# Group 2 of the attention normalised as features by queries, x squared and rounded in quarters, the first block's masks on VectorE

**Trace summary.** The page is one execution under the profiler, slowest core; times in us unless marked ns, Lnnn a source line. Parts: engine busy times, 40 slices in busy tenths (PEclk is TensorE's granted clock), DMA queues, the critical chain, the costliest instruction groups (busy, mean ns, idle before and its releaser), DMA issues.

```text
span 1826.3 us, 45622 instructions
## 1 busy us (share of the span) xinstructions
PE 1734.5 (95%) x19151; PEld 920.2 (50%) x19153; DVE 1364.6 (75%) x3691; ACT 858.7 (47%) x1020; POOL 453.4 (25%) x427
## 2 busy tenths in 40 slices
PE   7799999899999999999999999999999999999898
PEld 3344555445555545555455455554555455554454
DVE  8886688766888588865888768876688858887233
ACT  3566222873238622575316842287323862248421
POOL 6313120341114321142201512034110432113100
PEclk9999999999999999999999999999999999999899
DMA  7522541225412442215232163032541235202000
GB/s 203 145 74 50 127 105 36 61 50 127 105 36 68 93 111 70 70 35 132 72 82 73 27 162 93 25 84 50 127 105 36 63 79 128 73 29 53 7 1 24
DMA packets 71933, 141.17 MB, mean 77 GB/s; under 512 B 17392, under 2 KB 36464, under 8 KB 65776
## 3 DMA queue, kind: packets, MB, share of 16 engines
q1 hardware_dynamic: 71728, 138.25, 30.6%
HBM read 73.99 MB, written 57.41 MB: 72 GB/s over the span
## 4 chain that ended last, share of the span: by engine, by line
PE 71%; DVE 10%; ACT 9%; issue 6%; DMA 2%; POOL 1%; SPq 1%; POOLq 0%; DVEq 0%; ACTq 0%
PE psum L663 22%; PE psum L633 19%; PE psum L745 9%; ACT region L926 7%; PE psum L649 6%; PE psum L622 6%; DVE mx L1406 3%; PE psum L585 3%; PE psum L553 3%; PE psum L839 2%; PE psum L537 2%; DVE attn L1401 2%; DMA k_st<-scratch 1%; ACT v_all L890 1%; DVE rope_buf L1214 1%
## 5 line engine op out<-in xcount | busy, mean ns | idle before, releaser
L926 ACT ACTIVATE region<-psum 128x1024 f32<-128x1024 f32 x576 | 555.0, 1029 | 209.5 <-PE psum L663 209.1
L633 PE MATMUL psum<-region,w 128*128 128x512 f16 x2048 | 519.8, 378 | 0.0
L1401 DVE CUSTOM_DVE_ANT_0 attn<-psum,tri_sb 128x512 bf16<-128x512 f32 (+3 forms) x896 | 408.6, 486 | 95.8 <-PE psum L663 94.9
L663 PE MATMUL psum<-k_st,q_st 96*32 96x512 bf16 (+11 forms) x3766 | 452.3, 331 | 27.1 <-DVE mx L1406 11.2
L1406 DVE TENSOR_REDUCE mx<-psum 128x1 f32<-128x512 f32 (+3 forms) x640 | 402.0, 645 | 60.6 <-PE psum L663 54.8
L919 ACT ACTIVATE region<-psum 128x512 f16<-128x512 f32 x256 | 152.8, 597 | 548.7 <-PE psum L633 442.5
L663 PE MATMUL psum<-q_st,k_st 99*32 99x512 bf16 (+4 forms) x5976 | 333.6, 328 | 26.8 <-ACT region L926 19.2
L1081 POOL TENSOR_SCALAR_AFFINE_SELECT region<-region 128x512 f32<-128x512 f32 x256 | 170.3, 685 | 615.8 <-ACT region L926 615.3
L745 PE MATMUL psum<-region,v_all 128*32 128x256 f32 (+3 forms) x4096 | 321.1, 410 | 0.4 <-ACT region L926 0.4
L633 PEld LDWEIGHTS psum<-region,w 128*128 128x128 f16 x2048 | 195.1, 97 | 213.6
L663 PEld LDWEIGHTS psum<-k_st,q_st 96*32 96x32 bf16 (+3 forms) x3768 | 154.7, 96 | 243.4 <-DVE mx L1406 74.8
(11 more groups left out here) (149 smaller groups left out, 1431.5 us busy)
## 6 DMA issues: line engine op xcount, KB each, us to landing
scratch<-parts SPq DMA_DIRECT2D x62, 384.0 KB, 4.5
q_st<-scratch SPq DMA_DIRECT2D x31, 768.0 KB, 7.1
k_st<-scratch SPq DMA_DIRECT2D x31, 768.0 KB, 8.4
scratch<-parts SPq DMA_DIRECT2D x62, 256.0 KB, 4.6
x_res<-in_x SPq DMA_DIRECT2D x8, 1024.0 KB, 11.2
out<-y SPq DMA_DIRECT2D x16, 512.0 KB, 3.0
scratch<-parts SPq DMA_DIRECT2D x62, 128.0 KB, 4.5
region<-in_xt SPq DMA_DIRECT2D x7, 1024.0 KB, 5.0
```

The lines of the kernel that those rows point to most:

```text
L633: mm = pe.matmul(psum[:, q, :], w1[:, c, o * P:(o + 1) * P], a[:, c, :], start=(c == 0 and i == 0), stop=(c == 7 and i == 1), skip_group_c ...
L663: mm = pe.matmul(psum[i:i + columns[0], bank, col:col + n], weights[..., at + i:at + i + columns[0]], moving, start=start, stop=stop, skip ...
L926: act.activation(probs[:, U % RING, 2 * h:2 * h + 2, :], psum[:, 2 * h:2 * h + 2, :], ACT.Exp, scale=SCALE).then_inc(exp_done, 1)
L1401: op = dve.tensor_tensor_reduce(dump[:, bank % 4, col:col + end - a], psum[:, bank, col:col + end - a], tri_sb[:, BANK - end + a:BANK], 1. ...
```

**Old kernel.**

| what | value |
|---|---|
| time, median of three (lowest to highest) | 1823.54 us (1823.4 to 1825.81) |
| profiled execution | 1828.04 us, span 1826.3 us |
| TensorE matmuls busy | 1734.5 us (95%) |
| VectorE busy | 1364.6 us (75%) |
| ScalarE busy | 858.7 us (47%) |
| GpSimd busy | 453.4 us (25%) |
| chain that ended last, share of TensorE / VectorE / ScalarE | 71% / 10% / 9% |
| 60 to 165 us (first block's attention): TensorE's waits for the maxima on VectorE | 3.0 us |
| the same stretch: its waits for a DMA of the maxima into q_st | 2.7 us |
| the same stretch: its waits for the exponentials | 0.3 us |

**Reference program.**

```python
q, k = _rope(x @ wq), _rope(x @ wk)          # 16 heads of 16 features
scores = jnp.einsum('hbqd,hbkd->hbqk', q, k) * scale
scores = jnp.where(causal, scores, -jnp.inf)
attn = jax.nn.softmax(scores, axis=-1)
o = jnp.einsum('hbqk,hbkd->hbqd', attn, v)
x = _layernorm(x + o.reshape(b, s, D_V) @ wo)
h = jax.nn.relu(s0 * conn(k0, jnp.concatenate([x, -x], -1))) * 2
h = jax.nn.relu(s1 * conn(k1, h)) * 2
x = _layernorm(x + s2 * conn(k2, h))         # conn: weights +1 or -1
```

**Modification.** Group 2 joins groups 0 and 1: its sums are loaded, inverted, spread and multiplied in by GpSimd, and its result is packed into the lower half of what becomes the second operand of the output projection. Only group 3 is transposed and normalised by VectorE. The spread inverses lie in the first half of x1, the buffer of the first norm, instead of rope's `turned`, and the second operand lies in `o_t` instead of `region`. Three waits for `normed` fall away with that. The squares of x are taken in four instructions of 512 columns over four units, and the high part of x in four instead of two, both later than before; the sum over the partitions is four matmuls instead of one. In the first block, groups 1 to 3 have their mask added by VectorE's masked reduction, as all later blocks do, and no longer by TensorE.

```diff
@@ -96,7 +96,7 @@
 
 
 TURN_LATER = 2
-SCALES, SCALES_BEHIND = (2, None, 0), (2, 24)
+SCALES, SCALES_BEHIND = (2, None, 0), (2, 28)
 MX_ORDER = []
 for g in range(G):
     for n in range(HG * NMX):
@@ -111,8 +111,9 @@
 
 
 QUARTER = 512
-SQUARES_AT = (0, 5)
-ROUND_X = ((1, 3), (1, 5))
+QUARTERS = NC * S // QUARTER
+SQUARES_AT = ((0, 5), (0, 6), (0, 7), (1, 0))
+ROUND_X = ((1, 5), (1, 6), (1, 7), (2, 0))
 ROUND_W = (1, 6)
 W_LESS_AT = tuple(SCALES_AT + 22 + 2 * i for i in range(3))
 TURN_AT = [MX_ORDER.index((g, None, None)) for g in range(G)]
@@ -128,10 +129,10 @@
 MX_FIRST = TURN_AT[0] + 6
 
 
-OT_UNIT, SPLIT_UNIT = 3, 6
-
-
-DIRECT = 2
+SPLIT_UNIT = 6
+
+
+DIRECT = 3
 RECIP_UNIT = 3
 
 
@@ -155,6 +156,7 @@
 
 
 WHOLE_ROWS = 3
+WHOLE_MASKS = 1
 assert len(MX_AT) == len(MX_AT_FIRST) == G * NU
 STACK_OF = (0, 1, 2, 0)
 V_ROW = HD + 1
@@ -196,7 +198,7 @@
         y = sb("y", [P, 4, D], F32)
         x_l = y[:, :, :].rearrange("p t d -> p (t d)").bitcast(F16).rearrange("p (c n) -> p c n", c=NC)
         ones = sb("ones", [P, P], F32)
-        squares, bound, half_bits, up, power = (sb("squares", [P, 4], F32), sb("bound", [P, 4], F32),
+        squares, bound, half_bits, up, power = (sb("squares", [P, QUARTERS, 4], F32), sb("bound", [P, 4], F32),
                                                 sb("half_bits", [P, 4], U32), sb("up", [P, 4], F32),
                                                 sb("power", [P, 4], F32))
         down = sb("down", [P, 3], F32)
@@ -245,7 +247,7 @@
         o_t = sb("o_t", [P, S], F32)
         attn = sb("attn", [P, T, P], F32)
         attn_t0 = sb("attn_t0", [P, S], F32)
-        attn_t1 = region[:, 0:S]
+        attn_t1 = o_t
         attn_t = (attn_t0, attn_t1)
 
 
@@ -254,7 +256,7 @@
         o_second = x1_lo[:, :, :].rearrange("p c n -> p (c n)").bitcast(F32)
         o_bufs = (o_t, o_second)
         o_scaled = x1_hi[:, :, :].rearrange("p c n -> p (c n)").bitcast(F32)
-        recip_rows = turned
+        recip_rows = x1[:, 0:T // 2, :].rearrange("p t d -> p (t d)")
         sums = sb("sums", [P, S // 32], F32)
         sums_inv = sb("sums_inv", [P, S // 32], F32)
 
@@ -457,7 +459,8 @@
                 sp.wait_ge(normed, b * 4 + g + 1)
                 sp.sem_inc(sp_passed, 1)
                 for j in range(HG):
-                    sp.dma_start(attn_t0[HD * (HG * g + j):HD * (HG * g + j + 1), :],
+                    row = HD * (HG * (g % 2) + j)
+                    sp.dma_start(attn_t[g // 2][row:row + HD, :],
                                  o_scaled[32 * j:32 * j + HD, :]).then_inc(packed, 16)
 
             def load_x(b):
@@ -514,8 +517,12 @@
                 spread_inverses(b, 1)
                 max_rows(b, 3)
                 pack(b, 1)
+                load_sums(b, 2)
+                spread_inverses(b, 2)
                 if not last:
                     store_parts(b + 1, 0)
+                pack(b, 2)
+                if not last:
                     store_parts(b + 1, 1)
 
             first_stack()
@@ -574,7 +581,6 @@
                     elif n == 1:
                         if not first(b):
                             pe.wait_ge(cos_done, b * 4 + 1)
-                            pe.wait_ge(normed, b * 4 - 1)
                     elif first(b):
                         pe.wait_ge(cos_done, n - 1)
                     else:
@@ -683,11 +689,14 @@
                         pe.wait_ge(mx_read, b * MXB + e - 1)
                     if (g, j, u) == SCALES:
                         n0 = 0 if b == 1 else 3
-                        if 0 < b < B - 1:
-                            pe.wait_ge(squared, b + 3)
-                        pe.matmul(psum[:, mx_bank(b, e), n0:4], ones[:, :],
-                                  squares[:, n0:4] if 0 < b < B - 1 else id_sb[:, n0:4],
-                                  start=True, stop=True, skip_group_check=True).then_inc(mx_mm, 1)
+                        scaled = 0 < b < B - 1
+                        if scaled:
+                            pe.wait_ge(squared, b * QUARTERS + 3)
+                        pieces = [squares[:, i, n0:4] for i in range(QUARTERS)] if scaled else [id_sb[:, n0:4]]
+                        for i, piece in enumerate(pieces):
+                            mm = pe.matmul(psum[:, mx_bank(b, e), n0:4], ones[:, :], piece, start=(i == 0),
+                                           stop=(i == len(pieces) - 1), skip_group_check=True)
+                        mm.then_inc(mx_mm, 1)
                         yield
                         continue
                     if j is None:
@@ -696,7 +705,7 @@
                         yield
                         continue
                     for t, a, end, col in MX_UNITS[u]:
-                        masked = first(b) and end == (t + 1) * P
+                        masked = first(b) and g < WHOLE_MASKS and end == (t + 1) * P
                         rows = P if first(b) and g < WHOLE_ROWS else KR
                         mm = across(mx_bank(b, e), col, q_st[0:rows, buf, j, :], t * P, k_st[0:rows, buf, j, a:end],
                                     end - a, start=True, stop=not masked)
@@ -755,9 +764,8 @@
             def turn_o(b, g):
 
                 pe.wait_ge(o_copied, b * 8 + 2 * g + 2)
-                q = 4 if g < G - 1 else 2
                 for t in range(T):
-                    mm = turn(psum[:, q + t // 4, (t % 4) * P:(t % 4 + 1) * P], o_bufs[g % 2][:, t * P:(t + 1) * P])
+                    mm = turn(psum[:, 2 + t // 4, (t % 4) * P:(t % 4 + 1) * P], o_bufs[g % 2][:, t * P:(t + 1) * P])
                 mm.then_inc(ot_mm, 1)
 
             def attention(b, f, steps, last):
@@ -766,7 +774,6 @@
                 for g in range(G):
                     for u in range(NU):
                         n = (MX_AT if f is not None else MX_AT_FIRST)[NU * g + u]
-                        ot = u == OT_UNIT and g > DIRECT
                         if g == G - 1 and u == 0 and not last:
 
                             project_qk(b + 1, 0, 0)
@@ -788,12 +795,6 @@
                         else:
                             product = None
                         take(product, 1)
-                        if ot:
-                            assert n == 0
-                            pe.wait_ge(mx_read, b * MXB + taken)
-                            if g == G - 1 and not last:
-                                pe.wait_ge(cos_done, (b + 1) * 4 + 1)
-                            turn_o(b, g - 1)
                         take(steps, share[2])
                         take(product, 1)
                         take(steps, share[3])
@@ -929,30 +930,35 @@
             def copy_o(b, g, h):
 
                 act.wait_ge(pv_done, b * 36 + NU * g + (5 if h == 0 else NU))
-                if g >= DIRECT:
-                    act.wait_ge(normed, b * 4 + g - DIRECT + 1)
+                if g >= 2:
+                    act.wait_ge(normed, b * 4 + g - 1)
                 elif not first(b):
-                    act.wait_ge(ot_mm, (b - 1) * (G - DIRECT) + g + 1)
+                    act.wait_ge(wo_mm, b * T)
                 act.activation(o_bufs[g % 2][:, h * BANK:(h + 1) * BANK], psum[:, 6 + h, :], ACT.Copy).then_inc(o_copied, 1)
 
-            def square_all(b):
-
-                act.wait_ge(qk_mm, b * 4)
-                act.wait_ge(xt_loaded, b * 16 + 16)
-                if b > 2:
-                    act.wait_ge(mx_mm, (b - 2) * MXB + SCALES_AT + 1)
-                act.activation(x_h[:, :, :].bitcast(BF16), x_t, ACT.Square, scale=SQUARED,
-                               accum_out=squares[:, 3:4]).then_inc(squared, 1)
-                if b == 2:
-                    for n in range(3):
-                        act.wait_ge(squared, n + 1)
-                        act.activation(x_h[:, :, 0:D].bitcast(BF16), w_qkv[:, :, n, :], ACT.Square, scale=SQUARED,
-                                       accum_out=squares[:, n:n + 1]).then_inc(squared, 1)
-
-            def round_x(b, c):
+            def quarter(src, i):
+                return src[:, i // 2, i % 2 * QUARTER:(i % 2 + 1) * QUARTER]
+
+            def square_x(b, i):
+
+                if i == 0:
+                    act.wait_ge(qk_mm, b * 4)
+                    act.wait_ge(xt_loaded, b * 16 + 16)
+                    if b > 2:
+                        act.wait_ge(mx_mm, (b - 2) * MXB + SCALES_AT + 1)
+                act.activation(quarter(x_h, i).bitcast(BF16), quarter(x_t, i), ACT.Square, scale=SQUARED,
+                               accum_out=squares[:, i, 3:4]).then_inc(squared, 1)
+
+            def square_w():
+                for n in range(3):
+                    act.wait_ge(squared, QUARTERS + n)
+                    act.activation(x_h[:, :, 0:D].bitcast(BF16), w_qkv[:, :, n, :], ACT.Square, scale=SQUARED,
+                                   accum_out=squares[:, 0, n:n + 1]).then_inc(squared, 1)
+
+            def round_x(b, i):
                 act.wait_ge(up_done, b - 1)
-                act.wait_ge(squared, b + 2)
```

(37 more changed lines are left out.)

**After the run.** Change in run time: -0.77%.

The kernel after takes 1809.49 us (median of four, 1808.79 to 1809.6) against 1823.69 us: ratio 0.9923, interval 0.9908 to 0.9939, or 14.2 us less. Beside further kernels on another occasion it took 1811.24 us against 1822.97 us, ratio 0.9935 (0.9919 to 0.9951), 11.7 us less. Blocks are counted from 0 here; the third block of the rows is block 2.

A forecast was written before the change was run, and what follows sets the result against it. TensorE was taken to bound the places that the change touches. Transposes 7, masks 5 and quarters 0.5 sum to 12.5 us less than 1823.5, so about 1811 us, range 1803 to 1820.

The forecast's parts named there:

- The transposes of group 2: Between scores and products in each of eight blocks: dropping eight transposes gives about 8 us, of which 7 us arrive.
- The masks: First block, groups 1 to 3: 96 sets of four short matmuls leave TensorE, 5.8 us, counted as 5.
- The quarters of x: Squares and high parts of x in pieces: TensorE gains where it waits for exponentials, at most 1 us, counted 0.5.
- The longer hand-over of group 2: Group 2's added transfers, GpSimd product and pack land at about 623, hidden by 11 us of slack before the output projection.
- The feared way to the other side: GpSimd's added product delays its sine product, VectorE's rope runs late, each block loses 2 us: about 1832 us; slower 0.06.

**Why the prediction came out right, and what it missed.**

The change took 14.2 us off 1823.7 us (11.7 us when it was timed again), where 12.5 us was forecast. The main cause is TensorE work that is gone: eight transposes in each of eight blocks, and the first block's mask products. With these two parts alone, and x squared and rounded as before, the kernel took 1809.03 us, 13.9 us less than before. Blocks and groups are counted from 0. That the total came so near is in part luck: the two parts timed one by one gave 7.7 us, and the third, forecast as a small gain, cost time alone.

- **The transposes of group 2.** The step was that eight transposes, 1.02 us on TensorE, bound each block's last group, and that 7 of 8 us would arrive. In every trace without them the last group of blocks 1 to 6 takes 19.6 us (19.7 in one block in each of three traces) instead of 20.63, and the stretch behind it 0.13 us more; over eight blocks that is about 8 x (1.04 - 0.13) = 7.3 us. With eight transposes of other data left at the old place, and all else of group 2's change made, the last group was 20.63 us again and the kernel took 1826.31 us against 1821.07, 5.2 us more. That shows that the 1.04 us are TensorE's time and not the removed waits or VectorE's normalisation. ScalarE did not take the gain over; it still idles 1.40 us for TensorE in the unit behind.

- **The masks.** The step was 96 sets of four short matmuls at 0.06 us, 5.8 us, counted as 5. With this part alone the kernel took 1816.42 us, 6.2 us less (ratio 0.9969, 0.9957 to 0.998). The size was right, in part by luck of the execution. In the pair of traces the first block's group 1 is 4.7 us shorter, of which 2.1 us are a stop of TensorE that fell from 3.07 to 0.97 us, and its group 2, which has no such stop, is 1.2 us shorter. Over ten traces the first block's groups 0 to 2 take 86.0 us in the median with the masks on VectorE and 92.9 us with the masks on TensorE, and the two ranges (85.0 to 88.1 and 89.3 to 95.9) do not meet; how much of these 6.9 us is matmul time and how much shorter stops is not separated.

- **The quarters of x.** The step was 0.5 us gained. This is the one that missed: alone they made the kernel 4.4 us slower (ratio 1.0025, 1.0016 to 1.0035), and beside the other two parts their effect lies within the intervals (0.992 without them, 0.9923 and 0.9935 with them). In a block without a stop (block 4) they cost 0.61 us in group 1 and give back 0.41 us in group 2: one instruction of 1.91 us on ScalarE had delayed TensorE by less than the pieces and their later places do. At 0.2 us in each of six blocks that is an estimate of about 1 us; where the other 3 us are is open.

- **The longer hand-over of group 2.** The step was that 11 us of slack hide it. It is hidden but for at most 0.13 us a block, which the stretch behind group 3 is longer with the new hand-over, whether transposes are left in or not. The slack is smaller: the pack waited for the queue that was issuing the next queries' parts (6.70 us for six transfers), landed near 618.4 us, and the output projection began at 623.72, so 5.3 us. The feared way to the other side was that GpSimd's added product holds back its sine product, that rope runs late on VectorE, and that each block loses 2 us. Its first step came about: the sine product started directly behind the added one, at 610.41 us, and VectorE's rope waited 2.79 us for it instead of 1.41. The loss did not: the last group still took 19.6 us, so the 1.4 us did not reach TensorE.

- **What the sum left out.** The parts do not add up: alone they give 6.2, 1.5 and -4.4 us, together 14.2. Group 2's change alone shortened every last group and still took 1821.07 us, 1.5 us less. What differs is where TensorE's own instructions are fetched. Over ten traces, in blocks 2 to 7, group 1 takes 22.83 us (median of 38, 22.15 to 23.47) when a fetch of TensorE's instructions started in the 6 us before it, and 24.16 us (median of 22, 22.75 to 26.25) when none did. Then the next fetch starts 3.6 to 5.3 us into the group: in none of the 60 did one start from 1.5 us before the group to 3.5 us into it, while 1.5 MB of q and k were loaded. All 34 stops of TensorE over 0.6 us that no engine and no DMA ended (behind the first 60 us) end 2.4 to 2.9 us after a fetch started, so it is instructions that TensorE lacks in them. With 128 semaphore increments more at TensorE's start, group 2's change alone had other exposed blocks (those with no early fetch), 4.4 us of such stops instead of 9.7, and ran 7.2 us faster (10.6 us in the traces) once the 13.5 us of the longer start are taken off. By an estimate some 3 us of the 10.6 are a lower clock behind two of the stops. With the same increments the whole change was left 1.7 us faster, which is within the noise. So the stops and their cost in a stretch are shown; that the place of the code moves the whole time by several microseconds rests on one kernel, whose start was moved too. How much of the 14.2 us it makes up is open: 7.3 us of transposes and 6.2 us of masks are 13.5 us, and the 0.7 us left are far inside the interval of the measured gain (11.1 to 16.8 us).

On the fetches, the Trainium skill, page Runtime: NRT & Kernel Launch, section Instruction fetch mechanics, says that a sequencer refills its instruction memory by its own DMA queue in 16 KiB blocks of 256 instructions. The traces agree: 2.47 MB in 151 transfers are 16.4 KB each, and about 790 fewer TensorE instructions (19151 + 19153 against 18756 + 18756) came with three fewer. The same section calls the cost of crossing a block "mostly hidden"; here the measurement decides, and under a load of 1.5 MB it is 1.3 us a block in the medians.

The last block shows a second effect that is no part of the change's work. The rows are the busy times of the stretch with its last group, in the kernel before and then after; the number behind the engines' busy times is TensorE's mean granted clock:

```profile
1690.00:1711.00 21.00, 20.20 (x328) 9.28 (x324) 1.05 (x2) 16.75 (x19) 4.93 (x8) 0.86 0.07 12
```

```profile
1676.00:1693.00 17.00, 15.99 (x312) 7.17 (x308) 0.35 (x1) 16.02 (x18) 7.30 (x9) 1.00 0.17 35
```

That group took 20.15 us before and 16.96 us after. The transposes are 1.04 us of it. In the rest of the difference the clock was at its lower level, 1.2 GHz, for 5.2 us of the group before, and at 2.4 GHz throughout after; in two kernels without the transposes that had 3.4 us at the lower level the group took 18.02 us. Ahead of both TensorE had waited about as long for a DMA (2.44 and 2.41 us), so what decides it is open.

**What to carry to other kernels.**

Read what an operation costs from the chain of the stage where it stands, and keep a copy of it in place with other data if you want to know whether it is its time or its company that counts: here eight dummy transposes settled it. When parts of a change do not sum, compare the engine's idle times that nothing released, and look at when its own instructions were fetched; a few microseconds can hang on where a big load falls against them, so time single parts with care and trust the stage lengths that repeat in all blocks; a single pair of traces can mislead by several microseconds in the stretches where such stops and a lower clock fall. For an added hand-over, count also the time for which the issuing queue is busy, and not the transfers alone.

**What the runs showed of the hardware.**

- TensorE stops without any semaphore when its instructions come late. With a 16 KB fetch in the 6 us before the stretch in which 1.5 MB are loaded, the stretch took 22.83 us, without one 24.16 us (medians of 38 and 22). No fetch started in the 5 us around its beginning in any of the 60; 34 of 34 stops end 2.4 to 2.9 us after a fetch started; the longest single stop was 3.07 us.
- 128 semaphore increments at TensorE's start ran from 0.87 to 20.34 us, one every 0.15 us, and put its first matmul from 6.03 to 20.55 us in the kernel after.
- In the stretch of the last block's last group the granted clock was 0.86 or 1.00 in executions with about the same wait ahead (2.44 and 2.41 us), which is worth about 2 us there (20.15 less 16.96 less 1.04). In block 1's group 1 it was 0.87 or 1.00 in two executions of the kernel after, 26.88 and 23.59 us.
